# A pre-norm attention and ternary feed-forward layer: x in twelve buffers, half of layer norm 1 on ScalarE, one tile of layer norm 2 moved out of the attention

**Trace summary.** The page is one execution under the profiler, slowest core; times in us unless marked ns, Lnnn a source line. Parts: engine busy times, 40 slices in busy tenths (PEclk is TensorE's granted clock), DMA queues, the critical chain, the costliest instruction groups (busy, mean ns, idle before and its releaser), DMA issues.

```text
span 1187.1 us, 16799 instructions; the slowest of 8 cores (1184.0 to 1187.1 us)
## 1 busy us (share of the span) xinstructions
PE 1131.9 (95%) x5832; PEld 525.5 (44%) x5832; DVE 623.9 (53%) x906; ACT 571.0 (48%) x561; POOL 253.1 (21%) x326
## 2 busy tenths in 40 slices
PE   6899999999899986899999999999999999999998
PEld 2554443345344443444445444444444444444443
DVE  3648999311599998647884323323335224343211
ACT  1347898744667785747899533502124211215000
POOL 0440111140454565212241543000000000000000
PEclk9899999999999998899999989999999999999999
DMA  9799778853988887989853986575221672213741
GB/s 288 216 203 273 231 211 247 254 154 107 292 265 292 272 276 268 306 302 286 273 174 134 321 261 199 148 156 142 86 71 36 143 177 75 93 46 69 145 107 71
DMA packets 104195, 227.63 MB, mean 192 GB/s; under 512 B 55856, under 2 KB 55856, under 8 KB 91824
## 3 DMA queue, kind: packets, MB, share of 16 engines
q0 software_dynamic: 24976, 137.94, 38.6%
q1 hardware_dynamic: 70976, 72.89, 22.0%
q10 hardware_dynamic: 8160, 15.73, 4.3%
HBM read 188.83 MB, written 29.36 MB: 184 GB/s over the span
## 4 chain that ended last, share of the span: by engine, by line
PE 71%; DVE 9%; DMA 8%; issue 8%; ACT 2%; POOL 1%; SPq 1%; DVEq 0%; ACTq 0%; POOLq 0%
PE psA L933 16%; PE psA L945 16%; PE psA L974 9%; PE psC L974 9%; PE psA L875 5%; PE psC L911 5%; PE psA L838 3%; DMA stg<-wg_r 3%; PE psA L849 2%; PE psA L811 2%; DMA wqf<-wq_r 2%; DMA ut<-scr_tu 1%; DMA xs<-x 1%; DVE fh L1770 1%; DVE t L1764 1%
## 5 line engine op out<-in xcount | busy, mean ns | idle before, releaser
L933 PE MATMUL psA<-gt,qx 128*128 128x512 fp8e4 x1024 | 243.6, 381 | 3.8 <-DMA ut<-scr_tu 3.8
L945 PE MATMUL psA<-ut,qx 128*128 128x512 fp8e4 x1024 | 243.1, 380 | 0.5 <-DVE h L1887 0.5
L1338 ACT ACTIVATE sg<-psA,sclg 128x512 f32<-128x512 f32 x128 | 87.7, 685 | 313.2 <-PE psA L933 311.7
L1887 DVE SCALAR_TENSOR_TENSOR h<-psA,sclu,sg 128x512 f32<-128x512 f32 x128 | 95.9, 751 | 226.5 <-PE psA L945 203.7
L933 PEld LDWEIGHTS psA<-gt,qx 128*128 128x128 bf16 x1024 | 99.9, 98 | 123.0 <-issue 6.0
L945 PEld LDWEIGHTS psA<-ut,qx 128*128 128x128 bf16 x1024 | 100.2, 98 | 121.4 <-issue 2.9
L838 PE MATMUL psA<-xn_fm,qx 128*128 128x512 bf16 x512 | 115.3, 383 | 4.0 <-ACT S_sb L1245 4.0
L343 POOL TENSOR_SCALAR stg<-stg,wm,wnm 128x2048 f32<-128x2048 f32 x48 | 105.5, 2198 | 42.9 <-DMA stg<-wd_r 15.5
L974 PE MATMUL psC<-dt,k_fm 128*128 128x512 fp8e4 x512 | 111.2, 379 | 0.0
L974 PE MATMUL psA<-dt,k_fm 128*128 128x512 fp8e4 x512 | 111.2, 379 | 0.0
L1252 ACT ACTIVATE stg<-stg 128x2048 f32<-128x2048 f32 x48 | 91.4, 1905 | 4.6 <-DMA stg<-wg_r 3.9
(11 more groups left out here) (153 smaller groups left out, 1247.3 us busy)
## 6 DMA issues: line engine op xcount, KB each, us to landing
stg<-wg_r POOLq DMA_DIRECT2D x32, 1024.0 KB, 8.1
stg<-wu_r POOLq DMA_DIRECT2D x32, 1024.0 KB, 7.6
stg<-wd_r POOLq DMA_DIRECT2D x32, 1024.0 KB, 7.9
gt<-scr_tg SPq DMA_DIRECT2D x17, 512.0 KB, 5.8
ut<-scr_tu SPq DMA_DIRECT2D x17, 512.0 KB, 7.2
xs<-x SPq DMA_DIRECT2D x16, 512.0 KB, 10.5
x2r<-x SPq DMA_DIRECT2D x16, 512.0 KB, 7.1
scr_x<-x2r SPq DMA_DIRECT2D x16, 512.0 KB, 4.9
```

Of the source, the lines that this page charges most:

```text
L933: mm = e.matmul(psA[cc % 2][:, 0:512], qx[:, c, ic, :], gt[i][:, ic * 512:(ic + 1) * 512], start=(ic == 0), stop=(ic == NE - 1))
L945: mm = e.matmul(psA[cc % 2][:, 512:1024], qx[:, c, ic, :], ut[i][:, ic * 512:(ic + 1) * 512], start=(ic == 0), stop=(ic == NE - 1))
L1338: e.activation(out=sg[cc % 2][:], in_=psA[cc % 2][:, 0:512], func=AF.Silu, bias=0.0, scale=sclg[:, c:c + 1]).then_inc(a_sg, 1)
L1887: e.scalar_tensor_tensor(out=h[cc][:, oc * 512:(oc + 1) * 512], in0=psA[cc % 2][:, 512:1024], scalar=sclu[:, c:c + 1], in1=sg[cc % 2][:], ...
```

**Timings so far.**

| what | value |
|---|---|
| time, median of 3 runs | 1190.03 us (1189.59 to 1190.92) |
| time of the profiled execution | 1188.63 us |
| its span on the profiled core | 1187.1 us (cores: 1184.0 to 1187.1) |
| PE busy | 1131.9 us (95%) |
| DVE busy | 623.9 us (53%) |
| ACT busy | 571.0 us (48%) |
| POOL busy | 253.1 us (21%) |
| DMA | 227.63 MB, mean 192 GB/s |

**Reference program.**

```python
def attn(x):                      # x: 8 x 2048 x 1024
    q, k, v = x @ Wq.T + bq, x @ Wk.T + bk, x @ Wv.T + bv
    scores = q @ k.T / 32
    keep the 32 largest scores of each row, softmax over them
    return (softmax @ v) @ Wo.T + bo
def bitlinear(x, w):              # 8-bit activations, ternary weights
    s = 127 / max|x| of the row;  m = mean|w|
    return (round(x * s) / s) @ (clip(round(w / m), -1, 1) * m).T
x = x + attn(layernorm(x))
z = layernorm(x)
y = x + bitlinear(silu(bitlinear(z, w_gate)) * bitlinear(z, w_up), w_down)   # inner size 4096
```

**Change tried.** Twelve buffers hold x instead of six: four of the new ones lie in the second half of the buffer from which Wq is cast (each of their loads waits for one of its last four casts), two in the third stg buffer (its first load waits until tiles 10 and 11 are normalised). ACT normalises the even tiles of layer norm 1 in place of DVE. POOL negates the means of a pair of tiles and multiplies both by 1/sqrt, where it did so for the odd tile alone. The orders of all engines are rewritten: q' of the first four tiles starts between the first transposes, two parts of the second q' stand ahead of W', the eight W' stand together, and one of the tiles of layer norm 2 that were transposed ahead of the feed-forward part now comes within it.

```diff
-N_LN2A = 6
+N_LN2A = 5
...
+        sbuf(st, "wqf_hole", [128, 16384], U8)
+        xs_q = [sbuf(st, f"xs{i}", [128, E], F32) for i in range(6, 10)]
...
         Wq = sbuf(st, "Wq", [128, NE, E], BF16)
+        xs_q += [sbuf(st, f"xs{i}", [128, E], F32) for i in (10, 11)]
...
 def rstd1(t):                                   # POOL
+                e.tensor_scalar(out=mv[:, t - 1:t + 1, 0], in0=mv[:, t - 1:t + 1, 0], scalar1=-1.0,
+                                scalar2=None, op0=ALU.mult).then_inc(g_ve, 1)
...
-                e.tensor_scalar(out=mv[:, t, 0:1], in0=mv[:, t, 0:1], scalar1=rstd[:, t:t + 1],
-                                scalar2=-1.0, op0=ALU.mult, op1=ALU.mult).then_inc(g_nm, 1)
+                e.tensor_tensor(out=mv[:, t - 1:t + 1, 0], in0=mv[:, t - 1:t + 1, 0],
+                                in1=rstd[:, t - 1:t + 1], op=ALU.mult).then_inc(g_nm, 1)
...
 def wvo_load(i):                                # POOL queue
                 if i == 0:
                     e.wait_ge(v_cast, 12)
+                    e.wait_ge(d_x[1], 32)
...
 def stage_load(n):                              # POOL queue
+                elif n == 2:
+                    e.wait_ge(a_xn, 6)
+                    e.wait_ge(g_xn, 6)
...
 def x_load(t):                                  # SP queue
-                if t >= 6:
-                    e.wait_ge((v_xn, g_xn)[t % 2], (t - 6) // 2 + 1)
-                e.dma_start(out=xs[t % 6][:], in_=x_d[t * 128:(t + 1) * 128, :]
-                            ).then_inc(d_x[t % 6], 16)
+                if t >= 12:
+                    e.wait_ge((a_xn, g_xn)[t % 2], (t - 12) // 2 + 1)
+                elif 6 <= t < 10:
+                    e.wait_ge(v_cast, t + 7)
+                e.dma_start(out=xs[t % 12][:], in_=x_d[t * 128:(t + 1) * 128, :]
+                            ).then_inc(d_x[t % 12], 16)
...
+            def ln1_xn(t):                      # ACT, even tiles
+                e.wait_ge(g_nm, t // 2 + 1)
+                if t >= 4:
+                    e.wait_ge(p_t, PST["x", t - 4, 0] + 1)
+                e.activation(out=xnt[t % 4][:], in_=xs[t % 12][:], func=AF.Identity,
+                             bias=mv[:, t, 0:1], scale=rstd[:, t:t + 1]).then_inc(a_xn, 1)
...
 # order of ACT at the start, after the evictions of M
+            ln1_xn(0)
+            ln1_xn(2)
             xn_fm_out(0)
-            xn_fm_out(1)
+            ln1_xn(4)
             col_biases()
...
+            scores(0, 1)
+            abs_pass(0)
             scores(1, 0)
-            abs_pass(0)
-            scores(1, 1)
             abs_pass(1)
...
 # order of PE around the end of the attention
             trans_xq(5)
...
-            trans_xq(6)
             attnv(12)
...
-            for cc in range(4):
+            for cc in range(3):
                 gateup(0, 2, cc)
-            trans_xq(7)
+            trans_xq(6)
+            gateup(0, 2, 3)
```

More of the change, by code:

```diff
@@ L160, in _build @@
         with ExitStack() as st2:
-            xs = [sbuf(st2, f"xs{i}", [128, E], F32) for i in range(4)]
+            xs = [sbuf(st2, f"xs{i}", [128, E], F32) for i in range(4)] + xs_q
         Wp = sbuf(st, "Wp", [128, NE, E], BF16)
@@ L239, in _build @@
     d_wvo, d_bias, d_bo = sem("d_wvo"), sem("d_bias"), sem("d_bo")
-    d_x = [sem(f"d_x{i}") for i in range(6)]
+    d_x = [sem(f"d_x{i}") for i in range(12)]
     d_xr = [sem(f"d_xr{i}") for i in range(2)]
@@ L363, in _ @@
             rstd1(1)
+            ln1_xn(1)
             rstd1(3)
-            ln1_xn(1)
+            ln1_xn(3)
             rstd1(5)
-            ln1_xn(3)
             rstd1(7)
+            rstd1(9)
+            rstd1(11)
             ln1_xn(5)
-            rstd1(9)
             ln1_xn(7)
+            rstd1(13)
+            ln1_xn(9)
             wvo_load(0)
+            rstd1(15)
             wvo_load(1)
[L374 to L378, removed]
             ln1_xn(11)
-            for i in range(5, 8):
+            for i in range(2, 8):
                 wvo_load(i)
-            rstd1(13)
-            stage_load(0)
-            stage_load(1)
+            for i in range(3):
+                stage_load(i)
             ln1_xn(13)
-            stage_load(2)
-            rstd1(15)
             ln1_xn(15)
@@ L390, in _ @@
                 stage_load(i)
-            for i in range(3):
-                clip(i)
+            clip(0)
+            clip(1)
             ternary_store(0)
             stage_load(35)
+            clip(2)
             ternary_store(1)
@@ L982, in _ @@
             trans_xn(0)
-            trans_xn(1)
             col_biases()
-            for i in range(2, 6):
+            for i in range(1, 6):
                 trans_xn(i)
-            row_biases(0)
+            qprime(0, 0)
             trans_xn(6)
             trans_xn(7)
-            qprime(0, 0)
-            row_biases(1)
[L992 to L1001, removed]
+            qprime(0, 1)
+            trans_xn(8)
+            qprime(0, 2)
+            trans_xn(9)
+            trans_xn(10)
+            qprime(0, 3)
+            trans_xn(11)
+            trans_xn(12)
+            row_biases(0)
+            trans_xn(13)
+            scores(0, 0)
+            row_biases(1)
             trans_xn(14)
             trans_xn(15)
-            scores(0, 0)
-            row_biases(3)
+            row_biases(2)
             scores(0, 1)
             scores(1)
+            row_biases(3)
             scores(2)
-            wprime(0)
-            wprime(1)
+            qprime(1, 0)
             scores(3)
             trans_p(0)
-            wprime(2)
+            qprime(1, 1)
             for i in range(3):
-                qprime(1, i)
+                wprime(i)
             trans_p(1)
-            qprime(1, 3)
[L1018 to L1030, removed]
+            for i in range(3, 8):
+                wprime(i)
+            trans_p(2)
+            bias_row()
+            qprime(1, 2)
+            qprime(1, 3)
+            vprime(0)
+            trans_p(3)
+            for i in range(4, 7):
+                scores(i)
+            vprime(1)
+            vprime(2)
             scores(7)
-            for i in range(12):
+            for i in range(3, 11):
                 vprime(i)
             mean_bcast(0)
-            for i in range(12, 16):
+            for i in range(11, 16):
                 vprime(i)
-            trans_p(3, 1)
             qprime(2, 0)
@@ L1050, in _ @@
             scores(8)
-            scores(9, 0)
+            attnv(4)
+            scores(9)
             trans_xq(0)
-            scores(9, 1)
-            attnv(4)
             scores(10)
             attnv(5)
-            scores(11, 0)
+            trans_p(8)
+            scores(11)
             trans_xq(1)
-            scores(11, 1)
-            trans_p(8)
             attnv(6)
+            trans_xq(2)
             attnv(7)
-            trans_xq(2)
-            trans_p(9, 0)
+            trans_p(9)
             qprime(3, 0)
-            trans_p(9, 1)
-            for i in range(1, 4):
-                qprime(3, i)
+            qprime(3, 1)
+            trans_xq(3)
+            qprime(3, 2)
             attnv(8)
-            scores(12, 0)
-            trans_xq(3)
-            scores(12, 1)
+            qprime(3, 3)
+            trans_p(10)
+            scores(12)
+            attnv(9)
             scores(13)
+            trans_p(11)
+            scores(14)
+            attnv(10)
             trans_xq(4)
[L1075 to L1080, removed]
-            trans_xq(5)
[L1082 to L1085, removed]
-            trans_xq(6)
+            scores(15, 0)
+            trans_p(12)
+            scores(15, 1)
+            attnv(11)
+            trans_xq(5)
             attnv(12)
@@ L1091, in _ @@
             attnv(14)
-            for cc in range(3):
-                gateup(0, 0, cc)
+            gateup(0, 0, 0)
+            gateup(0, 0, 1)
             trans_p(15)
+            gateup(0, 0, 2)
             gateup(0, 0, 3)
@@ L1349, in h_round @@
                                  bias=m32c[:], scale=qs[:, c:c + 1]).then_inc(a_th, 1)
+            ln1_xn(0)
+            ln1_xn(2)
             xn_fm_out(0)
-            xn_fm_out(1)
+            ln1_xn(4)
             col_biases()
-            for i in range(2, 6):
+            for i in range(1, 6):
                 xn_fm_out(i)
-            row_biases(0)
+            ln1_xn(6)
+            ln1_xn(8)
+            qprime(0, 0)
             xn_fm_out(6)
             xn_fm_out(7)
-            qprime(0, 0)
-            row_biases(1)
-            xn_fm_out(8)
-            xn_fm_out(9)
-            qprime(0, 1)
-            xn_fm_out(10)
-            xn_fm_out(11)
-            qprime(0, 2)
-            xn_fm_out(12)
-            xn_fm_out(13)
-            row_biases(2)
-            qprime(0, 3)
+            ln1_xn(10)
+            qprime(0, 1)
+            xn_fm_out(8)
+            ln1_xn(12)
+            qprime(0, 2)
+            xn_fm_out(9)
+            xn_fm_out(10)
+            ln1_xn(14)
```

(136 more changed lines are left out.)

409 lines of the change are left out of this document (181 added, 228 removed).

**Forecast.** The prediction took PE to bound the kernel, with only its idle time to win. Minus 4 us at the scores and minus 2 us in the second half sum to minus 6, from 1190 to 1184 us, between 1177 and 1192.

**Outcome.** The edit hardly moved the run time (+0.29%).

The changed kernel takes 1193.39 us, the median of 22 runs. The kernel before took 1190.88 us in the same comparison. The ratio is 1.0029, with an interval of 1.0019 to 1.0039: slower by about 3.4 us, where 6 us less was forecast. (The medians include some runs in which the clock of a whole die had dropped; the ratios leave them out.)

What follows compares the result with a forecast made beforehand.

Steps and rivals of the forecast that it cites:

- PE bounds the kernel, and only its idle time can be won: Whole kernel: the change can only win PE's idle time, in layer norm 1 and the second half of the attention.
- Layer norm 1: 7 us of waits and half clock go: Layer norm 1: twelve x buffers remove PE's 5.8 us of waits and an estimated 2 us of half clock, minus 7 us.
- ACT's later first tile costs 3 us: Layer norm 1: ACT normalises tile 0 only after M's last evictions, so the first transpose comes about 3 us later.
- Minus 4 us at the scores: Front, at the scores: the gain of 7 us less the later first transpose leaves minus 4 us.
- The first weight chunk lands 4 to 5 us earlier, just enough: Scores: x no longer shares the DMA with Wv and Wo, so the chunk lands 4 to 5 us earlier, just enough.
- Second half: minus 3 us, plus 1 later: Attention's second half: one layer norm 2 tile less cuts waits for DVE's residual sums 3 us; feed-forward returns 1; net minus 2.
- The strongest way to slower: First weight chunk not earlier, abs_pass blocks ACT and psA, new DVE waits in second half: 1194 us; slower by over 0.2%: 0.16.

Runs made afterwards that it cites:

- second half alone: Kernel before up to the end of V', then the change's orders of all engines, with five layer norm 2 tiles in the attention: 1190.99 us, 1.0002.
- changed front alone: Changed kernel up to the end of V' (twelve x buffers, ACT normalising even tiles), then all orders of the kernel before: 1193.82 us, 1.0029.

**Why the prediction was wrong.**

**The main cause.** The change made the kernel 3.4 us slower because it made two loads of feed-forward weights land late, while the time is that of the slowest core. The mean core did not become slower (1184.9 us, before 1185.8, in the profiles). With both loads mended, and all else of the change kept, the kernel took 1187.69 us, 0.9985 (0.9973 to 0.9998) of the kernel before, instead of 1.0029 (1.0019 to 1.0039). That is 1.8 us faster, not the 6 that were forecast: the other part of the error is that the new front of the kernel (layer norm 1 up to the last V') won nothing, where 4 us were expected of it.

The first late load is that of the first gate and up weights. PE gets to them 5 to 6 us earlier, and the change issues an x tile ahead of them. The up weights landed 12.2 to 19.5 us after their issue, before 8.1 to 12.3. Three of eight cores waited, up to 3.5 us, and after the longest wait the next eight matmuls took 3.57 us instead of 1.89, at half the clock. The two cores hit hardest were the slowest at the end. This load pulls the cores apart: over the runs the slowest core lies 5.7 to 7.0 us above the mean core in three of the four kernels with the x tile ahead (the changed one, its second half alone, and the one with DVE normalising again; 4.4 us in the fourth, with a longer DVE list), and 3.3 to 4.9 us in all others. With the x tile's load put behind the weights again and nothing else, no core waited, and the kernel took 1190.05 us, 1.0009 (0.9997 to 1.0022).

The second lies where the change touches no work, in the last group of the feed-forward part (group 3). DVE's instruction list is 22 shorter, so that a fetch of DVE's instructions, which falls at the same place of the list, comes at 960 us instead of 937, just ahead of a load of up weights. That load then took 11.8 us instead of 8.9, and group 3 took 167.0 us on average and 169.7 on one core, where it took 165.8 on every core. With DVE's list of the kernel before shifted, and nothing of the change in it, the same load took 11.7 us, the group up to 169.6, and the kernel 1.0011 (0.9999 to 1.0024), which is not clear of the noise. With the changed kernel's DVE list made longer, the load took 8.7 us, the group 165.8 on every core, and the kernel 0.9995 (0.9984 to 1.0006) of before. How the fetch holds up the load inside the DMA engines was not shown, and part of the gain of the longer list, 4 us, stays unexplained. How the loss divides between the two loads is open as well: with DVE normalising again the second load is not late, and the kernel took 1.0036 of before, while four of eight cores waited at the first gate.

**Step by step.**

- *PE bounds the kernel, and only its idle time can be won:* right, but taken for one PE. There are eight, and the time is their maximum. This is one of the two steps that failed: the prediction summed the durations of one core, and had no term for weights that land late and hold up some cores more than others. In the profiles the slowest core went from 1.3 to 5.0 us above the mean, 3.7 us that the sum did not have. The other failed step is the sum of the front, below.
- *Layer norm 1: 7 us of waits and half clock go:* the waits of 5.8 us for DVE's tiles went, and the clock between 50 and 60 us rose from 0.50 to 0.82 on the slowest cores; as a mean over the cores, the stretch at 0.50 between 40 and 80 us went from 13.8 to 10.2 us. This part of the mechanism was right. But other waits took the place of those for DVE: between 40 and 130 us PE waited 7.8 us as a mean, before 7.0.
- *ACT's later first tile costs 3 us:* PE waited 3.18 us for it, and the first transposed tile was evicted 2.7 us later. But this term was too small for what ACT was given. ACT's busy time between 50 and 60 us went from 4.05 to 8.20 us, and the eighth transposed tile came out 5.1 us later. Still, with DVE normalising the even tiles again the kernel took 1193.42 us, 1.0036 (1.0023 to 1.0049): then PE waited 7.0 us for POOL's tiles instead (core 2). So giving the normalisation back to DVE doesn't mend the slowdown; what ACT's share costs by itself wasn't shown.
- *Minus 4 us at the scores:* this is the other step that failed. The first score eviction did come 5.2 us earlier, but at the end of the third tile's scores it was plus 0.2 us, and plus 0.8 at the last V'. The next point says where the lead went. With the changed front alone the kernel took 1193.82 us, 1.0029 (1.0006 to 1.0052). The front buys nothing, and carries the second late load.
- *The first weight chunk lands 4 to 5 us earlier, just enough:* it came 3.6 us earlier (the start of the first abs_pass, ACT's sum of |w| over one chunk, as a mean over the cores), and that was far from enough. This abs_pass now stands one score eviction earlier in ACT's order, and that order ran ahead, so ACT was ready for the chunk at 88.9 us instead of 94.7, 5.8 us earlier. It waited 4.6 us for it, before 2.4. At the second half-tile of the scores the front was still 2.3 us ahead of before; at the third it was 1.8 us behind, and PE waited 2.1 us for ACT's evictions (core 4). The prediction named this condition and then took it as met.
- *Second half: minus 3 us, plus 1 later:* the place was right, the reason and the sizes were not. Up to residual sum 15 the attention got 7.5 us shorter (5.4 up to PE's first gate matmul, its waits for the weights counted in). But PE's waits for residual sums, which were to shrink, are 13.6 us as a mean before and 13.7 after. What went are waits for ACT's evictions: 3.3 us for those of one set of transposed softmax tiles (PT_m) and 1.7 for scores. Groups 0 and 1, into which the tile of layer norm 2 moved, took 1.6 us more, where 1 was expected (group 0 took 3.4 more, group 1 1.7 less), and from residual sum 15 to DVE's first product of gate and up 2.5 us more passed. At the end of group 1 the mean core is 3.3 us to the good, counted from the last V'. With the second half alone the kernel took 1190.99 us, 1.0002 (0.999 to 1.0013): the mean core 2.5 us faster, the slowest not.
- *The strongest way to slower,* a first chunk that isn't earlier and new waits for DVE: it named 1194 us, near the outcome, mostly for another reason. One part of it did happen: the earlier abs_pass held ACT up, and PE with it, which cost the front its lead. But the chunk did come earlier, and the new waits further on were for DMA, not for DVE; that the number fits is luck.

In the two profiles the sum is: front plus 0.8 us to the last V' (forecast minus 4), second half and groups 0 and 1 minus 3.3 (forecast minus 2), groups 2 and 3 plus 1.6 (no term), together minus 0.9 for the mean core. The slowest core lies 5.0 us above the mean instead of 1.3, so its span is 2.8 us longer. Of the 8.8 us between that and the forecast, the front is 4.8, the spread of the cores 3.7 and groups 2 and 3 1.6; the second half gave 1.3 back.

**What to carry to other kernels.**

Where the time is the slowest core's, compare the cores' spans and their spread first: a change can leave the mean core alone and still be slower, through a wait that only some cores meet. When an engine gets to a stage earlier, look at what it will load there and at what is issued just ahead of that load; here the order of two issues was worth about 2 us (1.0029 to 1.0009, measured on two chips, each against the kernel before). And a list of instructions that gets shorter moves the later fetches of that engine to other moments of the work, so if a stage slows down that the change doesn't touch, look at the instruction queue beside its loads. And where a forecast holds only if a load lands early enough, work out when it is needed in the new order: here ACT needed its chunk 5.8 us earlier and got it 3.6 us earlier.

**What the runs showed of the hardware.**

An 8 KB fetch of DVE's instructions that started 0.15 to 0.84 us ahead of a 512 KB load of up weights (on 31 of 32 cores) went with a mean landing of 10.9 to 11.8 us in four kernels, against 8.3 to 8.9 us in the five in which that fetch came at another time. The 2 to 3 us between them are far more than 8 KB of traffic would explain, which is 0.03 us at the 268 GB/s of the stretch from 420 to 465 us. The transposing DMA next to it was late too (9.0 to 12.4 us after its issue in the kernel before, 10.4 to 13.7 in the changed one). In two of the five kernels another fetch of the same queue started 1.2 to 2.3 us behind the load, and the load was not late.

The Trainium skill, "Runtime: NRT & Kernel Launch", section "Instruction fetch mechanics", says that an engine's sequencer fetches its instructions ahead by a DMA queue of its own, and that the cost is mostly hidden. The trace shows two such queues. The page has blocks of 16 KiB; one queue fetches 16 KB at a time here, the other, on which DVE's fetches fall, 8 KB. Whether DVE itself waited for them was not measured; the cost that the runs show lay on another engine's data, since PE waited up to 2.14 us (core 2 of the changed kernel) for the load beside the fetch.

A wait of 2 to 3.5 us in full matmul work cost more than its length. The granted clock was 0.50 of full speed behind the 3.52 us wait at the first gate, and 16 matmuls took 6.55 us there instead of 3.78.
